# The last chunk's closing layer norms: DVE and ACT share them, POOL is left out, and the store is cut in two

**Trace summary.** One profiled execution on the slowest core, in us unless ns is written; L12 is line 12 of the kernel. 1 busy time (PEld: TensorE's weight loads), 2 busy tenths in 40 slices (PEclk: granted clock), 3 DMA queues, 4 the chain that ended last, 5 costly groups with the idle time before them and its releaser, 6 DMA issues.

```text
span 1401.4 us, 28923 instructions
## 1 busy us (share of the span) xinstructions
PE 1309.3 (93%) x9158; PEld 927.4 (66%) x9158; DVE 1031.8 (74%) x3961; ACT 1086.6 (78%) x2706; POOL 476.2 (34%) x579
## 2 busy tenths in 40 slices
PE   4999999948999999999999999999799999999994
PEld 2566666525666676676666676767587877787773
DVE  4688888725777777777777777776467888878886
ACT  2588888747898888888888889888487777777772
POOL 2032223153334433334433334443222233323323
PEclk9999999978999999999999999999899999999997
DMA  2000000020000000000000000000041111111200
GB/s 68 3 4 4 4 4 4 4 77 1 9 8 7 7 8 0 7 7 7 7 7 0 7 7 7 7 0 1 9 101 46 53 43 55 53 53 41 58 23 16
DMA packets 26628, 29.21 MB, mean 21 GB/s; under 512 B 2045, under 2 KB 16951, under 8 KB 26551
## 3 DMA queue, kind: packets, MB, share of 16 engines
q1 hardware_dynamic: 26550, 28.22, 7.1%
HBM read 25.46 MB, written 2.23 MB: 20 GB/s over the span
## 4 chain that ended last, share of the span: by engine, by line
PE 81%; DVE 6%; ACT 6%; issue 3%; POOL 2%; DMA 1%; SPq 0%; POOLq 0%; ACTq 0%; DVEq 0%
PE twin L876 11%; PE twin L887 10%; PE bank L750 9%; PE twin L770 6%; PE bank L780 6%; PE bank L633 5%; PE twin L793 4%; PE twin L572 4%; PE twin L761 3%; PE twin L759 3%; PE twin L566 3%; PE bank L740 2%; PE twin L726 2%; PE twin L727 2%; PE twin L728 2%
## 5 line engine op out<-in xcount | busy, mean ns | idle before, releaser
L416 POOL TENSOR_TENSOR shared<-shared,rblk 128x384 f32<-128x384 f32 x256 | 211.9, 828 | 402.2 <-DVE rblk L1347 402.2
L1131 ACT ACTIVATE twin<-twin,vcols 128x512 f32<-128x512 f32 x256 | 171.6, 670 | 83.5 <-PE twin L876 81.7
L1436 DVE TENSOR_TENSOR hid_lo<-twin,hid_hi 128x512 fp32r<-128x512 f32 x256 | 166.3, 686 | 64.5 <-ACT hid_hi L1138 59.6
L1207 DVE TENSOR_REDUCE nm<-twin 128x4 f32<-128x1024 f32 x128 | 156.8, 1225 | 54.9 <-PE twin L566 48.3
L442 POOL TENSOR_TENSOR khat<-khat,rr 128x512 f32<-128x512 f32 x56 | 72.7, 1298 | 263.4 <-DVE rr L1453 263.4
L1352 DVE COPY shared<-twin 128x384 f32<-128x384 f32 x256 | 142.1, 555 | 13.0 <-PE twin L770 3.5
L978 ACT ACTIVATE hTres<-twin 128x1024 f32<-128x1024 f32 x128 | 131.7, 1030 | 20.7 <-PE twin L572 20.4
L1138 ACT CAST hid_hi<-twin 128x512 fp32r<-128x512 f32 x256 | 147.7, 614 | 0.0
L750 PE MATMUL bank<-sq,blockones 128*128 128x512 f32 x256 | 137.1, 617 | 4.6 <-ACT sq L1046 2.2
L770 PE MATMUL twin<-ident,shared 128*128 128x128 f32 x768 | 133.0, 282 | 3.4 <-POOL shared L416 1.8
L1337 DVE CUSTOM_DVE_ANT_0 shared<-twin,causal 128x128 f32<-128x128 f32 x256 | 73.2, 286 | 77.2 <-issue 76.1
(11 more groups left out here) (175 smaller groups left out, 3301.7 us busy)
## 6 DMA issues: line engine op xcount, KB each, us to landing
work<-gates_t SPq DMA_DIRECT2D x64, 256.0 KB, 3.2
fin<-in_L_ffn_w SPq DMA_DIRECT2D x16, 256.0 KB, 2.8
xres<-in_L_attn_x SPq DMA_DIRECT2D x4, 512.0 KB, 6.8
out<-fin SPq DMA_DIRECT2D x8, 256.0 KB, 2.4
stk<-nmT SPq DMA_DIRECT2D x64, 8.0 KB
wqkvo<-in_L_ffn_Wq SPq DMA_DIRECT2D x1, 512.0 KB, 3.6
wqkvo<-in_L_ffn_Wk SPq DMA_DIRECT2D x1, 512.0 KB, 4.9
wqkvo<-in_L_ffn_Wv SPq DMA_DIRECT2D x1, 512.0 KB, 5.3
```

The source lines that it names most:

```text
L416: nc.gpsimd.tensor_tensor(pr, pr, rblk[:, p % 2, t, :].unsqueeze(2).broadcast_to([P, 3, P]), ALU.mult).then_inc(b_pn, 1)
L1131: nc.scalar.activation(HB[c][:, :], HB[c][:, :], ACT.Gelu_apprx_tanh, bias=vcols[:, b1_at:b1_at + 1], scale=1.0).then_inc(c_gelu, 1)
L1207: nc.vector.tensor_reduce(dst, SR[:, :].rearrange("p (t i s) -> p t i s", t=2, i=ST), X_AXIS, ALU.max, negate=True).then_inc(a_max, 1)
L1436: nc.vector.tensor_tensor(hid_lo[:, s % 2, c, :], HB[c][:, :], hid_hi[:, s % 2, c, :].bitcast(F32), ALU.subtract).then_inc(c_lo, 1)
```

**Starting point.**

| What | Value |
|---|---|
| time, median of 3 | 1400.98 us (1396.86 to 1400.99) |
| the profiled execution's own time | 1403.19 us |
| its span | 1401.4 us |
| granted TensorE clock, mean | 0.981 |
| PE busy | 1309.3 us (93%) |
| DVE busy | 1031.8 us (74%) |
| ACT busy | 1086.6 us (78%) |
| POOL busy | 476.2 us (34%) |
| store of one chunk, 256 KB, issue to landing, median | 2.4 us |

**Computes.**

```python
def layernorm(x, g, b, eps=1e-05):
    mu = jnp.mean(x, axis=-1, keepdims=True)
    var = jnp.var(x, axis=-1, keepdims=True)
    return (x - mu) * jax.lax.rsqrt(var + eps) * g + b
...
    exp_out = jnp.einsum('bsef,efd->bsed', hid, w2) + b2
    moe = jnp.einsum('bse,bsed->bsd', gate, exp_out)
    return layernorm(moe, ln_g, ln_b)
x = L0_attn_x      # (16, 256, 128)
...
x = x + _layernorm(_L0_ffn_ref(...), axis=-1)      # _layernorm: (x - m) / sqrt(v + eps), no gain or offset
```

**Change tried.** Only the last chunk (chunk 7) is treated otherwise. The sum of its last expert is made on DVE. Both norms take their reciprocal root from ACT, as exp(-0.5 ln(v + eps)), where DVE had a shift and three Newton steps; ACT loads the table for it after its last cast. While ACT does so, DVE subtracts the mean (first norm: and multiplies by the gain). Then one DVE operation for each tile multiplies by the root and adds the offset, in the second norm the residual. The store is issued in two halves of two tiles each.

```diff
--- before.py
+++ after.py
@@ -228,6 +228,7 @@
         w_hi, w_lo, c_x_hi, c_x = (sem(n) for n in ("w_hi", "w_lo", "c_x_hi", "c_x"))
         c_h, c_gelu, c_hi, c_lo, c_e, c_gate, c_acc, c_tr, c_link, c_fin = (
             sem("c_" + n) for n in ("h", "gelu", "hi", "lo", "e", "gate", "acc", "tr", "link", "fin"))
+        l_centred, l_mv, l_ln, l_rstd, l_rows = (sem("l_" + n) for n in ("centred", "mv", "ln", "rstd", "rows"))
         c_gt_ps, c_gt, c_nrm, c_mul, c_aff, c_nrm2 = (sem("c_" + n) for n in ("gt_ps", "gt", "nrm", "mul", "aff", "nrm2"))
 
         def added(s):
@@ -311,8 +312,12 @@
                     if e == 6 and ch >= 2:
                         store(ch - 2)
             store(NCH - 2)
-            store(NCH - 1)
-            sp.wait_ge(s_out, 16 * NCH)
+            for half in range(2):
+                tiles = slice(half * CT // 2, (half + 1) * CT // 2)
+                t0 = (NCH - 1) * CT + half * CT // 2
+                sp.wait_ge(c_fin, NCH + half)
+                sp.dma_start(out_rows[:, t0:t0 + CT // 2, :], fin[:, (NCH - 1) % 2, tiles, :]).then_inc(s_out, 16)
+            sp.wait_ge(s_out, 16 * (NCH + 1))
 
 
         @block.gpsimd
@@ -467,7 +472,7 @@
 
             b_keep_input(NB - 1)
             for s in range(1, NCH * NE + 1):
-                if (s - 1) % NE >= 1:
+                if (s - 1) % NE >= 1 and s < NCH * NE:
                     c_add(s - 1)
                 if s > NE and s % NE == 4:
                     c_affine(s // NE - 1)
@@ -475,8 +480,6 @@
                     c_result(s // NE - 2)
                 if s % NE == 3 and s // NE + 1 < NCH:
                     c_split(s // NE + 1)
-            c_affine(NCH - 1)
-            c_result(NCH - 1)
 
 
         carried = [0]
@@ -1143,6 +1146,12 @@
                     if c >= 1:
                         c_high(s, c - 1)
                 c_high(s, FC - 1)
+            nc.scalar.preload_act_table_set("natural_log_exp_and_others")
+            for n in range(2):
+                act.wait_ge(l_mv, n + 1)
+                nc.scalar.activation(rs_a[:, :], mv[:, 0:CT, 1], ACT.Ln, bias=epsln[:, :], scale=1.0).then_inc(l_ln, 1)
+                act.wait_ge(l_ln, n + 1)
+                nc.scalar.activation(rs_y[:, :], rs_a[:, :], ACT.Exp, scale=-0.5).then_inc(l_rstd, 1)
 
 
         @block.vector
@@ -1483,8 +1492,47 @@
                 if s > NE and s % NE >= 2:
                     c_tail(s // NE - 1, s % NE - 2)
             c_gated(NCH * NE - 1)
-            for step in range(6):
-                c_tail(NCH - 1, step)
+            s_last = NCH * NE - 1
+            dve.wait_ge(c_gate, s_last + 1)
+            dve.wait_ge(c_acc, added(s_last) - 1)
+            nc.vector.tensor_tensor(acc[:, :], acc[:, :], tmpg[:, s_last % 2, :], ALU.add).then_inc(c_acc, 1)
+
+            def l_stats(tiles):
+                for i, t in enumerate(tiles):
+                    last = nc.vector.bn_stats(bst[:, i, :], t)
+                link(last)
+                carry_wait()
+                for i in range(CT):
+                    last = nc.vector.bn_aggr(mv[:, i, :], bst[:, i, :])
+                last.then_inc(l_mv, 1)
+
+            ch = NCH - 1
+            tr = [TR[:, i * P:(i + 1) * P] for i in range(CT)]
+            rows = [tmp[:, i, :] for i in range(CT)]
+            dve.wait_ge(c_fin, ch)
+            dve.wait_ge(c_tr, ch + 1)
+            l_stats(tr)
+            dve.wait_ge(l_mv, 1)
+            for i in range(CT):
+                nc.vector.scalar_tensor_tensor(rows[i], tr[i], mv[:, i, 0:1], gnat[:, 0, :], ALU.subtract, ALU.mult).then_inc(l_centred, 1)
+            dve.wait_ge(l_rstd, 1)
+            for i in range(CT):
+                dve.wait_ge(l_centred, i + 1)
+                nc.vector.scalar_tensor_tensor(nrm[:, i, :], rows[i], rs_y[:, i:i + 1], gnat[:, 1, :], ALU.mult, ALU.add).then_inc(l_rows, 1)
+            dve.wait_ge(l_rows, CT)
+            l_stats([nrm[:, i, :] for i in range(CT)])
+            dve.wait_ge(l_mv, 2)
+            for i in range(CT):
+                nc.vector.tensor_scalar(rows[i], nrm[:, i, :], mv[:, i, 0:1], None, ALU.subtract).then_inc(l_centred, 1)
+            dve.wait_ge(s_out, 16 * (NCH - 2))
+            dve.wait_ge(l_rstd, 2)
+            for i in range(CT):
+                t = ch * CT + i
+                dve.wait_ge(l_centred, CT + i + 1)
+                last = nc.vector.scalar_tensor_tensor(fin[:, ch % 2, i, :], rows[i], rs_y[:, i:i + 1], xres[:, t * P:(t + 1) * P],
+                                                      ALU.mult, ALU.add)
+                if i % 2 == 1:
+                    last.then_inc(c_fin, 1)
 
 
 # ---- launch: one core; inputs and output as the reference has them ----
```

**Outcome.** The kernel needs nearly the same time, 0.47% less.

| | time, us | against the kernel before |
|---|---|---|
| before | 1400.87 median (1396.86 to 1401.21, 6 runs) | |
| with the change | 1393.33 median (1391.09 to 1395.29, 6 runs) | ratio 0.9953, 95% interval 0.9938 to 0.9968 |

The account below looks back on a forecast made before the run. PE sets the pace over most of the span, but the change acts behind the last matmuls, on a serial chain. Savings of 0.65 + 3.9 + 2.5 + 0.1, or 7.1 us, gave 1393.9 us, range 1389.5 to 1397.3 us.

Parts of the forecast that it names:

- one claim: Behind the last matmuls, from about 1382.6 us, each piece waits for the one before, so cuts there come off the end.
- the two norms: Last chunk: first root, norm, gain and offset save 3.9 us; second root, norm and residual save 2.5 us.
- this cover: First norm of the last chunk: four operations out of PSUM (1.4 us) hide ACT's two small ones.
- the end of the table load: ACT's table load falls behind its last cast, 4 us and more before the first root is asked for.
- the tail behind the last result: End of the kernel: stays at 2.7 us; a half store may take 0.1 us less.
- Making the last sum on DVE: Last expert's sum: 0.69 us on DVE for 1.27 us on POOL; with the handovers about 0.65 us saved.
- the price of the operations that take the place of the old normalisation: Last chunk's norms: four operations out of PSUM take 1.4 us, as before; the second norm's take 1.12 us.
- The operations that follow: Last chunk's norms: four operations from SBUF, estimated at 1.2 us from the 1.12 us of four simpler ones.
- the transposes: Between last sum and first norm: statistics and transposes stay as they were, nothing saved.
- The rival that the changed programs shift the stages before by more than the gain: Stages before: changed DVE, ACT and POOL programs; a 10 us shift gives 1404 us; slower by over 0.3% with 0.02.

**Why the prediction was right.**

It gave 1393.9 us, and 1393.33 us were measured, against 1400.87 us before. It rested on one claim: behind the last matmuls every piece waits for the piece before it, so a microsecond cut there is one gained at the end. The runs bear this out, and three terms of the sum were too small: those of the two norms and that of the store.

**The main cause** is that the last chunk's chain, from the last gate operation to the end, shrank from 18.79 to 10.68 us. Its largest part is the two reciprocal roots. With the roots put back on DVE, and all else as in the changed kernel, the chain was 15.41 us, 4.73 us longer: each root is twelve small operations that each wait for the one before, and takes 2.37 us. The other 3.38 us of the 8.11 us come from the joined operations, the last sum and the store.

**The roots vanish only because the norm was split.** With the roots alone moved to ACT and the old normalisation kept, DVE stood still for 0.6 us before each normalisation, and the roots brought 3.64 us instead of 4.73 us. Subtracting the mean needs no root, so in the changed kernel DVE does that while ACT's two operations run (0.30 and 0.21 us). The prediction foresaw this cover. It put the end of the table load 4 us and more ahead of the first root; it was 7.3 us ahead. The Trainium skill, "ScalarE: Activation LUTs", section "What ACT_TABLE_LOAD costs", puts a table load at about 1283 ns and each per-partition operand of an activation at about 93 ns; the trace agrees, with 1.28 us for the load alone, and with 297 ns for the logarithm, which has a bias column, against 206 ns for the exponential, which has none (the function differs too, and no run separates the two).

**Gain, offset and residual inside DVE's operations, and the sum on DVE.** Without ACT's roots, but with all the rest, the change saved 3.38 us. The first norm with gain and offset then took 4.58 instead of 6.46 us, the second with the residual 4.30 instead of 4.83 us, the sum 0.78 instead of 1.40 us, and the tail behind the last result 2.31 instead of 2.74 us, while transposes and statistics took 0.08 us more. Making the last sum on DVE instead of POOL was foreseen to save 0.65 us and saved 0.61 us. The Trainium skill, "VectorE: DVE Perf Modes", section "The TRN2 errata — SBUF-src ops pay a fixed extra latency per instruction", gives 691 ns for an fp32 add of two tensors of 512 columns, and the trace has 0.69 us.

**Too small: the two norms, 3.9 and 2.5 us foreseen, 4.24 and 2.90 us measured.** The step that was off is the price of the operations that take the place of the old normalisation: 1.4 us for four out of PSUM and 1.12 us for the four subtractions, as the old ones took with a mean and a root as two per-partition columns. The new ones have one column. Out of PSUM the old took 404 ns each and the new 345 ns; from SBUF 344 and 284 ns. With a second column of ones added to the subtractions they took 343 ns each again and the chain grew by 0.22 us; with a constant instead they took 281 ns. For the operations out of PSUM the same cause is only argued, since kind and operands differ there. The operations that follow were priced at 1.2 us and took 1.14 us, and they start 0.08 and 0.09 us before the last of the operations ahead of them ends (1386.76 against 1386.84 us, and 1390.04 against 1390.13 us), which the sum did not count. In the first norm the sum is also loose in itself: its figures, 6.4 less 2.6 us, give 3.8 us and not 3.9 us, and counted to the start of the statistics the old piece is 6.46 us.

**Too small: the tail behind the last result, 0.1 us foreseen, 0.42 us measured.** With the last chunk stored in one piece again, it was 2.74 us, as before, and with the halves 2.3 us: 1.9 instead of 2.3 us from issue to landing. The Trainium skill, "DMA: Bandwidth & Descriptors", section "Anatomy of one DMA — SWDGE (gpsimd) path", reckons about 2.0 us plus bytes / 436e9 for a DMA on that path. These stores go by SyncE's queue, another path. An estimate by the page's figures would be 2.6 us for 256 KB and 2.3 us for 128 KB, 0.30 us less; the runs show 2.3 and 1.9 us, 0.4 us less, and they decide.

**How the errors met the measured time.** The prediction's terms came to 7.15 us, given as 7.1 us, the traces' chains show 8.11 us, and the medians lie 7.5 us apart. The first norm saved 0.34 us more than foreseen, the second 0.40 us and the store 0.32 us; the last sum saved 0.04 us less and the transposes took 0.06 us more, which leaves 0.96 us. That the forecast time is within 0.6 us of the median is partly luck. The times of the kernel before alone range from 1396.15 to 1404.43 us over 19 executions, and the interval of the gain, 4.5 to 8.7 us, holds both 7.1 and 8.11 us. The rival that the changed programs shift the stages before by more than the gain did not come about.

**What to carry to other kernels.**

When the last tile has no next tile to hide behind, write its tail separately and for latency. The form of the loop (POOL for gain, offset and residual, roots by small steps) cost its full length at the end; whether the new form would help or harm inside the loop, no run shows. Split a norm so that what doesn't need the root runs while another engine makes it, and fold offset or residual into the operation that applies it. ACT's roots alone saved 3.64 us, all the rest alone 3.38 us, and both together 8.11 us, 1.09 us more than their sum. Judge such a change on the stretch that it touches, counted from a fixed event. And look at which buffers an engine's older work still holds, and where the program waits for them. With the last sum left on POOL, the changed kernel's stretch was 1.0 us longer and not the 0.6 us between the two engines' additions, because DVE's statistics then waited for older work that POOL did behind the sum.

**What the hardware showed that was not expected.**

**The traces differ before the last stage, by up to 7.4 us.** In the eight traces, one for each kernel, the first gelu of the expert stage starts between 1000.4 and 1007.8 us, though nothing ahead of it differs but the position of instructions. From there to the last gate operation all eight take 373.9 to 374.4 us. The gelu's group (count, ns min/median/max, first and last start) in the changed kernel and in the one with the constant (the changed kernel, in which the four subtractions of the second norm also multiply by 1.0):

```profile
L1134 ACT ACTIVATE twin<-twin,vcols x256: 662/664/691, 1007.8 to 1375.4; 128x512 f32<-128x512 f32 x128
```

```profile
L1134 ACT ACTIVATE twin<-twin,vcols x256: 662/666/688, 1000.4 to 1367.7; 128x512 f32<-128x512 f32 x128
```

The windows around the change of stage (length, busy us of PE, PEld, DVE, ACT and POOL with counts, granted clock, DMA share, GB/s), again the changed kernel and the one with the constant:

```profile
970.00:990.00 20.00, 16.74 (x121) 10.54 (x121) 14.99 (x84) 15.87 (x54) 10.84 (x13) 0.98 0.00 1
990.00:1010.00 20.00, 14.94 (x69) 11.53 (x70) 3.79 (x16) 4.85 (x10) 1.40 (x3) 0.67 0.00 0
```

```profile
970.00:990.00 20.00, 15.59 (x120) 9.70 (x118) 12.92 (x69) 12.65 (x45) 10.38 (x12) 1.00 0.00 1
990.00:1010.00 20.00, 14.91 (x75) 12.30 (x76) 7.18 (x22) 11.61 (x22) 0.40 (x1) 0.91 0.11 27
```

While the last batch of the second attention drains and PE has gaps, the granted clock of this window is 0.67 in one and 0.91 in the other, a mix of the levels 2.4 and 1.2 GHz. The kernel with only the roots moved also has 0.91 and an early first gelu (1003.2 us); the others have 0.67 to 0.74 and start it at 1005.9 us or later.

The lead has two parts. The first is there long before: the second attention masks its scores from 326.3 to 986.7 us in the changed kernel and from 322.6 to 982.8 us in the one with the constant, which is 3.7 us earlier at the start and 3.9 us at the end.

```profile
L1346 DVE CUSTOM_DVE_ANT_0 shared<-twin,causal x256: 284/286/290, 326.3 to 986.7; 128x128 f32<-128x128 f32 x128
```

```profile
L1346 DVE CUSTOM_DVE_ANT_0 shared<-twin,causal x256: 284/286/290, 322.6 to 982.8; 128x128 f32<-128x128 f32 x128
```

The second arises between the last masked scores and the first gelu. This takes 17.6 us in the kernel with only the roots moved to ACT and in the one with the constant; 20.1 us in the kernel before, in the one that stores the last chunk in one piece and in the one that leaves the last sum on POOL; and 21.1 to 21.3 us in the changed kernel, in the one with both roots put back on DVE and in the one whose subtractions have a second column. The granted clock between 980 and 1000 us goes with it: 1.00 and 0.96 in the first two, 0.83 in the next three and 0.74 in the last three. Here is this window of 980 to 1000 us, which ends ahead of the first gelu in every trace, in the kernel with only the roots moved, in the one with one store and in the changed kernel:

```profile
980.00:1000.00 20.00, 12.65 (x101) 8.78 (x100) 9.20 (x50) 7.29 (x26) 6.65 (x8) 1.00 0.00 1
```

```profile
980.00:1000.00 20.00, 14.91 (x100) 10.26 (x98) 8.21 (x46) 6.44 (x24) 6.65 (x8) 0.83 0.00 1
```

```profile
980.00:1000.00 20.00, 15.26 (x92) 10.19 (x91) 8.75 (x47) 7.34 (x28) 7.15 (x9) 0.74 0.00 1
```

The first two mask their last scores at nearly the same time (985.6 and 985.8 us), so the lead does not explain the clock. PE needs 12.65 us for 101 matmuls at 1.00, and 15.26 us for 92 at 0.74. That the lower clock makes this stretch longer fits, but what made the clock differ stays open, no run isolates it, and what makes the difference ahead of 326 us is not shown either. One trace for each kernel also cannot tell a difference between executions from one between kernels. Nor is the chip alone the reason: the kernel with the second column ran on the same chip as the one with the constant and starts its first gelu at 1006.2 us.

**The second per-partition column** of DVE's 128x128 subtraction from SBUF costs 59 ns (343 against 284 ns). The column of ones costs as much as the root did in the kernel before (344 ns), and a constant in its place costs nothing (281 ns).
